# Scores and maxima of the first two attention units moved into the last units of a scan

### What does this kernel compute?

```python
# fourth block: a linear recurrence over the sequence, 16 states a channel
x_proj = x @ proj_in_w.T + proj_in_b
delta = jax.nn.softplus(x_proj @ B_w.T)
sigA = jax.nn.sigmoid(A)
def step(h, inp):
    x_t, d_t = inp
    h = h * sigA + x_t[:, :, None] * d_t[:, None, :]
    y_t = h.sum(axis=1) @ C_w.T + D_param * x_t
    return (h, y_t)
...
y = y @ proj_out_w.T + proj_out_b + x
# fifth block: 16 heads, 512 queries, 128 latent keys a batch, keys limited by seg_id
kv_c, q_c = kv @ W_kvc, q @ W_dq
scores = (q_nope . k_nope + q_rope . k_rope) * scale
scores = jnp.where((k_ids <= seg) & (k_ids >= seg - 8), scores, -1e30)
out = (softmax(scores) @ v) @ W_o
```

### What was edited?

The scores of attention units 0 and 1 are issued at the head of unit 31, and their maxima after scans 59 and 60. The banks 0 and 1 that they need come free because the decays 60 to 63 use banks 2 and 3 only. In units 12 to 31 some padding is added and some removed, the key ropes and the fifth state sums come later, and the steps of the second half come one scan earlier on VectorE. On GpSimd two of the eight key rotations come after the layer norm's `rstd_of` and `shift_of`, and on ScalarE one `spread_out` comes earlier.

```diff
+        EARLY = 2
+        def decay_bank(m):
+            return bank[m % 4 if m < 60 else 2 + m % 2]
...
             # TensorE, attention loop
-                    if u < U:
+                    if EARLY <= u < U:
...
-            PADDING = {14: 1, 19: 1, 22: 2, 23: 1, 26: 1, 27: 1, 28: 1, 29: 1, 31: 2}
+            PADDING = {12: 1, 13: 1, 14: 1, 22: 1, 23: 1, 26: 1, 27: 1, 28: 1, 29: 1}
...
                     if m >= 4:
-                        pe.wait_ge(sem("s_scan"), m - 3)
-                    padding(bank[m % 4][:, :], PADDING.get(n, 0))
-                    mm(bank[m % 4][:, :], decay_pick[:, q, c * P:(c + 1) * P], group_parts[half][j],
+                        pe.wait_ge(sem("s_scan"), m - 3 if m < 60 else m - 1)
+                    padding(decay_bank(m)[:, :], PADDING.get(n, 0))
+                    mm(decay_bank(m)[:, :], decay_pick[:, q, c * P:(c + 1) * P], group_parts[half][j],
...
             for n in range(SCAN_UNITS):
+                if n == 31:
+                    pe.wait_ge(sem("s_scan"), 58)
+                    pe.wait_ge(sem("k_add"), 4)
+                    for u in range(EARLY):
+                        scores4(u, bank[u]).then_inc(sem("a4_sc"), 1)
                 decays(n)
...
                 if n == 12:
                     step_sizes(1)
+                    padding(bank[5][:, :], 2)
...
-                if n == 18:
-                    key_ropes(1, 0)
                 if n == 17:
                     state_sums(3)
                 if n == 19:
-                    key_ropes(1, 1)
+                    key_ropes(1, 0)
                 if n in (18, 20):
                     final(3, (n - 18, n - 17), out3)
                 if n == 21:
+                    key_ropes(1, 1)
+                if n == 22:
                     pe.wait_ge(sem("kr_out"), 4)
                     state_sums(4)
...
-            pe.wait_ge(sem("s_scan"), 2 * SCAN_UNITS - 2)
-            pe.wait_ge(sem("k_add"), 4)
...
             # VectorE: negated_maxima(n, ring, u) holds the old body of the loop
-                    if u < U:
+                        if u >= EARLY:
+                            negated_maxima(n, ring, u)
...
             # VectorE, after scan(m)
-                if m == 26:
+                if m == 25:
                     positive_part(1)
-                if m == 28:
+                if m == 27:
                     step_done(1)
...
+                if m in (59, 60):
+                    negated_maxima("a4_", (0, 1), m - 59)
...
-                if m == 37:
+                if m == 38:
                     residual3(0)
                     residual3(1)
-                if m == 40:
+                if m == 41:
                     residual3(2)
                     residual3(3)
```

More of the change, by code:

```diff
@@ L1135, in _, with scores4 @@
             mixing(6)
-            for n in range(SCAN_UNITS):
+            def scores4(u, o):
+                b, p, qt = u // 16, u // 2 % 8, u % 2
+                n = NPAIR * b + p
+                o3 = o[:, :].rearrange("p (j k) -> p j k", j=2)
+                if n < SPLIT_FROM:
+                    if qt == 0:
+                        pe.wait_ge(sem("q_add"), n + 1)
+                        pe.wait_ge(sem("q_lat"), n + 1)
+                    for j in range(2):
+                        last = mm(o3[:, j, :], qm[:, query_slot(n) + j, qt * P:(qt + 1) * P],
+                                  (keys_a, keys_b)[j][:, b * S:(b + 1) * S], start=True, stop=True,
+                                  skip_group_check=True)
+                    return last
+                if qt == 0:
+                    pe.wait_ge(sem("k_low"), 2 * (b // 2) + 2)
+                    pe.wait_ge(sem("q_low"), n - SPLIT_FROM + 1)
+                for j in range(2):
+                    at = j * S + qt * P
+                    last = product3(o3[:, j, :], [pair_parts[:, query_slot(n) + r, at:at + P] for r in range(2)],
+                                    [key_parts[j][:, r, b * S:(b + 1) * S] for r in range(2)], True, True)
+                return last
+            for n in range(SCAN_UNITS):
+                if n == 31:
[3 more added lines that the diff above has]
+                        scores4(u, bank[u]).then_inc(sem("a4_sc"), 1)
                 decays(n)
@@ L1226, in next_queries @@
                     ln_transposes(4, 0)
[L1228 to L1248, removed]
             def apply4(g, o):
@@ L1463, in mixing_weights, with negated_maxima @@
                 gate_parts(of_half(6, half, 8), 8, slice(4 * half, 4 * half + 4)).then_inc(sem("f_alpha"), 1)
+            def negated_maxima(n, ring, u):
+                s3 = bank[ring[u % len(ring)]][:, :].rearrange("p (j k) -> p j k", j=2)
+                dve.wait_ge(sem(n + "sc"), u + 1)
+                if u % 16 == 0:
+                    dve.wait_ge(sem("mask"), 2 * (u // 16) + 2)
+                if u >= RING[n]:
+                    dve.wait_ge(sem(n + "tr"), u - RING[n] + 1)
+                for j in range(2):
+                    last = dve.tensor_tensor_reduce(
+                        probs_slot(n, u)[:, j, :], s3[:, j, :], mask_m[:, 2 * (u // 16) + u % 2, :], -1.0, 3.0e38,
+                        ALU.add, ALU.min, neg_max[:, u % RING[n], j:j + 1])
+                last.then_inc(sem(n + "max"), 1)
             def attention(n, causal_keys, ring, extra=None):
@@ L1742, in scan @@
                 dve.wait_ge(sem("s_uT"), m + 1)
-                dve.tensor_tensor_scan(hs[:, G % 2, c, j, :], bank[m % 4][:, :], xpT[:, c, half * HALF:(half + 1) * HALF],
+                dve.tensor_tensor_scan(hs[:, G % 2, c, j, :], decay_bank(m)[:, :], xpT[:, c, half * HALF:(half + 1) * HALF],
                                        0.0, ALU.mult, ALU.add).then_inc(sem("s_scan"), 1)
@@ L1854, in rotate_next @@
                         normalise(4, i)
-            dve.wait_ge(sem("mask"), 2)
             attention("a4_", False, (0, 1), rotate_next)
@@ L2280, in _ @@
             parts_of_group(0, 0)
+            spread_out(6)
             parts_of_group(0, 1)
@@ L2284, in _ @@
             parts_of_group(0, 3)
-            spread_out(6)
             high_of_mixed(6)
@@ L2661, in _ @@
                 biased(i)
-            for half in range(2):
-                for part in range(4):
-                    rotate_keys(half, part)
+            for part in range(4):
+                rotate_keys(0, part)
+            rotate_keys(1, 0)
+            rotate_keys(1, 1)
             rstd_of(3, (0,))
             shift_of(0, 3)
+            rotate_keys(1, 2)
+            rotate_keys(1, 3)
             key_low(0)
```

### What did one profiled run look like?

How to read it: one execution, slowest core, us unless ns; L and a number is a source line. 1 busy time by engine, 2 the same in 40 slices (tenths; PEclk the granted TensorE clock), 3 DMA queues, 4 the chain that set the end, 5 groups by cost and what they waited for, 6 DMA issues and landing times.

```text
span 675.2 us, 12433 instructions
## 1 busy us (share of the span) xinstructions
PE 637.2 (94%) x4419; PEld 494.1 (73%) x4419; DVE 470.7 (70%) x1045; ACT 348.3 (52%) x803; POOL 317.2 (47%) x427
## 2 busy tenths in 40 slices
PE   8989989999999989888999999999999999999995
PEld 5856667867856435557788888876678888888884
DVE  6567668975728988988766878873565666666656
ACT  4756536364255543427888888784542222222224
POOL 5315623511204805326697766775434444444421
PEclk9999999999999989999999999999999999999998
DMA  7000006200100200000111021000111111111001
GB/s 261 10 2 2 2 2 224 92 1 1 47 1 28 67 1 1 0 2 15 27 27 30 25 95 33 25 18 20 51 48 48 48 47 48 48 48 48 0 1 64
DMA packets 15949, 26.30 MB, mean 39 GB/s; under 512 B 3792, under 2 KB 10672, under 8 KB 15504
## 3 DMA queue, kind: packets, MB, share of 16 engines
q1 hardware_dynamic: 15600, 25.24, 11.6%
q10 hardware_dynamic: 288, 0.26, 0.1%
HBM read 20.90 MB, written 1.05 MB: 33 GB/s over the span
## 4 chain that ended last, share of the span: by engine, by line
PE 75%; DVE 14%; ACT 5%; issue 3%; POOL 2%; DMA 1%; SPq 1%; POOLq 0%; DVEq 0%; ACTq 0%
PE psum L527 40%; PE psum L1254 5%; PE psum L1265 4%; PE psum L588 4%; DVE A L1743 3%; PE psum L643 2%; PE psum L685 2%; PE psum L1051 2%; DVE A L1541 2%; DVE A_rounded L1618 1%; PE psum L649 1%; PE psum L1042 1%; PE psum L565 1%; PE psum L865 1%; DVE stats L1409 1%
## 5 line engine op out<-in xcount | busy, mean ns | idle before, releaser
L527 PE MATMUL psum<-parts 128*128 128x512 f32 (+2 forms) x1407 | 245.4, 328 | 4.5 <-ACT A L2264 2.7
L527 PEld LDWEIGHTS psum<-parts 128*128 128x128 f32 (+1 forms) x1407 | 212.3, 190 | 32.9 <-ACT A L2264 3.5
L2401 ACT ACTIVATE A<-psum 128x512 f32<-128x512 f32 x44 | 26.3, 598 | 115.6 <-PE psum L527 115.5
L1997 ACT ACTIVATE probs<-probs,neg_max 128x256 f32<-128x256 f32 x128 | 63.8, 500 | 35.3 <-DVE neg_max L1480 34.8
L1873 DVE TENSOR_TENSOR A<-A,psum 128x512 f32<-128x512 f32 x44 | 30.2, 687 | 70.7 <-ACT A L2401 53.4
L1743 DVE TENSOR_TENSOR_SCAN A<-psum,A 128x512 f32<-128x512 f32 x64 | 73.9, 1203 | 4.6 <-PE psum L1042 4.6
L2488 POOL TENSOR_SCALAR probs<-probs,row_rec 128x256 f32<-128x256 f32 x128 | 61.4, 496 | 22.7 <-DVE row_rec L1489 19.7
L1480 DVE CUSTOM_DVE_ANT_0 probs<-psum,ctxT 128x256 f32<-128x256 f32 x128 | 48.7, 417 | 31.9 <-PE psum L527 31.5
L527 PE MATMUL psum<-parts,A_rounded 128*128 128x256 f32 x372 | 56.4, 285 | 0.8 <-DVE A_rounded L1618 0.8
L527 PEld LDWEIGHTS psum<-parts,A_rounded 128*128 128x128 f32 x372 | 49.2, 190 | 2.9 <-issue 1.5
L1911 DVE TENSOR_TENSOR parts<-A,parts 128x512 fp32r<-128x512 f32 x44 | 48.0, 1091 | 0.1
(11 more groups left out here) (304 smaller groups left out, 1222.1 us busy)
## 6 DMA issues: line engine op xcount, KB each, us to landing
A<-in_experts SPq DMA_DIRECT2D x12, 384.0 KB, 2.9
C<-in_experts SPq DMA_DIRECT2D x10, 384.0 KB, 3.0
C<-parts_plain SPq DMA_DIRECT2D x108, 32.0 KB, 1.9
A<-in_w_o SPq DMA_DIRECT2D x1, 2048.0 KB, 13.2
x_tok<-in_x_tok SPq DMA_DIRECT2D x1, 1024.0 KB, 6.9
ctxT<-in_ctxT SPq DMA_DIRECT2D x1, 1024.0 KB, 9.3
A<-in_w_uqT SPq DMA_DIRECT2D x1, 768.0 KB, 7.1
out<-x_tok SPq DMA_DIRECT2D x6, 128.0 KB, 1.9
```

The lines of the kernel that those rows point to most:

```text
L527: ins = mm(o, left[l], right[r], start=first and n == 0, stop=last and n == 2, skip_group_check=True)
L1997: last = af(slot, scores, ACT.Exp, scale=-1.0, bias=neg_max[:, u % RING[n], j:j + 1], accum_out=row_sum[:, u % RING[n], j:j + 1])
```

### How fast was the old version?

| | before |
|---|---|
| median of 3 runs | 673.41 us (673.33 to 675.15) |
| the profiled execution: time, span | 677.0 us, 675.2 us |
| busy share of TensorE, VectorE, ScalarE, GpSimd | 94%, 70%, 52%, 47% |
| first to last start of the 64 scans | 203.6 to 295.8 us |
| one scan, median | 1.198 us |
| granted TensorE clock of the execution | 0.992 |

### Did it help?

New time over old: 1.016, so slower.

The change makes the kernel slower: 686.12 us median (684.81 to 690.87, 4 runs) against 674.03 us (673.33 to 675.15, 4 runs), a ratio of 1.016 with a 95% interval of 1.0129 to 1.0192 (the quotient of these two medians alone is 1.018). The profiled execution after took 686.5 us with a span of 684.8 us, 9.6 us more than the span before. The medians differ by 12.1 us, 2.5 us more than the spans, because the profiled execution before (677.0 us) was slower than each of the four behind its median; the traces here can't place these 2.5 us. The forecast was 676.0 us, 672.3 to 679.2 us.

The account below looks back on a forecast made before the run. The prediction took VectorE to bound the last scans, with TensorE's single queue at the seam to attention. It summed 673.4 + 3.9 for later products + 1.0 for clock - 2.3 for middle units = 676.0 us, range 672.3 to 679.2 us.

Parts of the forecast that it names:

- the wait and where it arises: Seam to attention: after scan 59 VectorE waits behind decay 61, group 6 sums and unit 0 scores, about 3.4 us idle.
- a low clock in the stall: Seam: during VectorE's wait TensorE has only two decays and no padding, so a lower clock costs 1 us.
- one slow group of state sums: Group 2, before the change: 3.06 us instead of 1.92 at granted clock 0.89, the precedent for the clock loss.
- the scores taken out of the last queue: Seam: unit 1 scores leave TensorE's queue between last state sums and output products, saving about 1.1 us.
- the 3.9 us of the sum: Seam: products behind scan 63 start about 3.9 us later, while scan 63 itself ends about 4.9 us later.
- the gain of 2.3 us in the middle units: Middle units: padding, earlier second-half step sizes and spread key ropes win 2.3 us of VectorE's 2.9 us idle.
- Its first step: Units 12 and 13: padding may bring back the 1.1 us lost in the slow state sums of group 2.
- the prediction's strongest way to the other side: Middle units win back nearly all VectorE idle time, some 6 us, outweighing the stall: 671.3 us; faster had 0.10.
- the side: Whole kernel: slower 0.59, within 0.3% 0.31, faster 0.10.
- the sum on record: Whole kernel: 673.4 + 3.9 (later products) + 1.0 (clock) - 2.3 (middle units) = 676.0 us.

### Why was the prediction wrong?

**The main cause.** The scores of the first attention unit were put behind the last state sums but one in TensorE's queue, while VectorE must take their maxima before it may start scan 60. VectorE waited 6.41 us there, and most of the work it waited for ran at about half clock (0.53 granted from 293 to 299 us). With the early scores and maxima alone, the middle units left as before, the kernel took 685.17 us, 1.0145 times (1.0093 to 1.0197) the kernel before; without it, and with all the rest of the change, 676.14 us, 1.0 times. With the scores of both units moved ahead of the decays of unit 30 and nothing else altered, the wait was gone and the kernel took 678.16 us, 1.0046 times.

**Right: the wait and where it arises.** The prediction said that VectorE would stand after scan 59, behind a decay, the state sums and the scores, for about 3.4 us, and that the maxima add 1.5 us ahead of the last scan. With TensorE's gaps padded and the order kept, so that the clock stayed whole, the wait was 3.51 us. In the kernel after, the scans 58 to 63 ended 301.33 + 3.45 - 290.10 = 14.7 us after their start, against 6.8 before; less the wait of 6.4 us that leaves 1.5 us for the two maxima (each some 0.7 us).

**Wrong by size, and the largest error: the clock.** The prediction added 1 us for a low clock in the stall. It measured 4.6 us: the stretch from scan 58 to the first output product took 19.4 us with the change and 14.8 us with padding in the gaps. The prediction put the thin work into the stall and its two decays, and took the price from one slow group of state sums. But the clock fell before the sums and scores that VectorE waits for, and stretched the stall itself. The step that the prediction lacked is that decay 60 waits too: it counted only the wait of decay 61 for scan 59. Before the change TensorE could issue the decays 60 and 61 as early as after scans 56 and 57, and went on to the sums; with two banks decay 60 waits for scan 58, TensorE was idle for 2.86 us and then did one decay of 0.50 us, another 0.61 us of idle time, and decay 61 already took 0.79 us. The granted clock over 288 to 312 us was 0.72 instead of 1.00. Unit 30 had no padding before either, so the missing padding of unit 31 is not what lowered the clock first. So the sums (3.64 us instead of 1.92) and the scores stretched the wait that VectorE stood in, 6.41 us instead of 3.5, and the last sums cost 1.7 us again. The Trainium skill, page "TensorE: Matmul & The Clock Gate", section "What's actually happening", says that the default state is throttled and that activity releases the throttle, and its table has two states, 1.2 and 2.4 GHz. The durations here agree: the same sums took 1.92 or 3.64 us.

**Wrong: the scores taken out of the last queue saved nothing.** The prediction took 1.1 us off, since the scores of unit 1 no longer stand between the last sums and the output products. But these products wait for VectorE to weigh the sums. Before, that was hidden under the scores: the last sums started at 297.02 us and the output product at 299.85 us, 2.8 us later. With the gaps padded it was 301.80 - 298.98, again 2.8 us, with 0.89 us of it idle. The work that was moved had filled a wait. So the order alone cost 14.8 - 9.7 = 5.1 us, and not the 3.9 us of the sum (its own terms, 3.4 and 1.5 less 1.1, make 3.8).

**Wrong: the gain of 2.3 us in the middle units.** Its first step, that padding in units 12 and 13 brings back the time of slow state sums, came true. The state sums of group 2 took 1.92 us instead of 3.06, and the first decay of the second half, for scan 32, started at 247.43 us instead of 250.03. The lead was then lost again in two places where the clock was lower than before. Rows of the timeline after (TensorE), and the rows of before that answer to them:

```profile
238.62 1.92 PE L1056 MATMUL psum<-A,C 128*32 128x512 f32 x16
...
247.43 1.22 PE L1047 MATMUL psum<-A_rounded,decay_pick 128*128 128x512 f32 x2 [2.00 <-ACT A_rounded L2244]
...
251.73 3.14 PE L1056 MATMUL psum<-A,C 128*32 128x512 f32 x16
...
270.39 0.66 PE L550 MATMUL psum<-ident,x_tok 128*128 128x128 f32 x4 [1.87 <-ACT x_tok L2318]
...
273.27 2.64 PE L1106 MATMUL psum<-xT,C 128*96 128x512 f32 x4
```

```profile
250.03 0.73 PE L1042 MATMUL psum<-A_rounded,decay_pick 128*128 128x512 f32 x2 [1.99 <-ACT A_rounded L2229]
...
253.16 2.74 PE L1051 MATMUL psum<-A,C 128*32 128x512 f32 x16
...
274.06 1.93 PE L1101 MATMUL psum<-xT,C 128*96 128x512 f32 x4 [0.31 <-ACT xT L1975]
```

The lead of 2.6 us was 1.4 us at the state sums of group 3 and 0.8 us at the query latents (L1106); these took 2.64 us instead of 1.93, and with their end nothing of it was left: 275.9 us against 276.0. With the middle of the change alone the time was that of before, 1.0 times with an interval of 0.2% to either side. Which of the edits in the middle moved the fall of the clock was not tried one by one. From the first scan to scan 58 the two traces with the middle as before took 86.6 and 86.8 us; of the four with the new middle two took 84.4 and 84.2 us, the other two 86.0 and 86.2. So the gain is there in some executions and lost in others, and none comes near the 6 us of the prediction's strongest way to the other side. (That way's 671.3 us also leaves out the 1.0 us for the clock.) The slow sums that the gain was read from stand in a profiled execution that was 3.6 us above the median it was taken off; whether they are slow in the others too isn't shown.

**Right: the side.** The prediction gave slower the largest chance. Put together, 5.1 us for the order, 4.6 us for the clock and nothing in the middle make 9.7 us, which is what the trace has; the sum on record had 3.9, 1.0 and -2.3 us. The three errors all go one way. The medians are 12.1 us apart. The 2.4 us beyond the trace's 9.7 lie in the kernel before: its profiled execution took 677.0 us and the four behind its median 673.33 to 675.15, and no trace shows where these won.

### What carries over to other kernels?

When work is moved into another engine's loop, place it where the engine that feeds it has a gap, and check what stands ahead of it in that engine's queue: here one unit earlier turned a wait of 6.4 us into none. Fewer banks in a rotation can make the producer wait where the consumer does not: here TensorE stood 2.86 us while VectorE was busy, and the lower clock of the products behind made 4.6 us of the 9.7 us lost. Before a piece is counted as saved, look for the wait that it hid.

### What did the runs show of the hardware?

After a gap of 2.86 us, one decay of 0.50 us and a further gap of 0.61 us, TensorE's products took 1.9 times as long (state sums 3.64 us against 1.92). With ten products of padding in that gap, 2.58 us of them and 0.31 us of idle time behind, they took 1.92 us and the granted clock was 1.00. Shorter gaps were followed by the same: with the scores one unit earlier, the last sums took 3.62 us after idle times of 0.82 and 1.82 us with a decay of 0.50 us between them. In the kernel before, the last sums took 1.92 us after idle times of 1.18 and 1.10 us with four score products (1.13 us) between them. Which part of that difference kept the clock, the shorter gap, the work between or the padding ahead, was not tried.
